# Relative values in tiles of 32 columns, softmax sums from a column of ones

## The diff under test

The relative-value tiles get half as many columns on both sides: a stationary tile holds 2 table rows (32 columns), the moving side 16 heads x 2 query rows (32 columns), and four tiles lie side by side. The results of one block of query rows fill one PSUM bank, in two halves of 8 steps. VectorE picks the wanted products of a half in one operation. The fold takes four stationary matrices of 32 columns and runs once for each block of rows. The row sums of the softmax are no longer accumulated by ScalarE's exponential: each head's values get a 17th column of ones, and the sum comes out of the product with the values; VectorE takes its reciprocal from `ap_t`. The spare PSUM place that the last steps used goes away.

```diff
-TILE = 4
+TILE = 2
 TILES = P // (TILE * DK)
 GROUP = TILES * TILE
 NG = P // GROUP
...
-        self.fold = sb("fold", [P, VPAD])
+        self.pick_mask = sb("pick_mask", [P, TILE])
+        self.fold = sb("fold", [P, TILES, VPAD])
...
             nc.gpsimd.memset(values[:], 0.0).then_inc(v_zeroed, 1)
+            pool.wait_ge(v_zeroed, 1)
+            nc.gpsimd.memset(values[:].rearrange("p b t (h d) -> p (b t h) d", d=VPAD)[:, :, DK:DK + 1], 1.0).then_inc(v_zeroed, 1)
...
-                nc.vector.tensor_reduce(shared.fold[:, 0:DK], identity[:].rearrange("p (k d) -> p d k", d=DK), AX.X, ALU.add).then_inc(fold_ready, 1)
+                for a in range(TILES):
+                    nc.vector.tensor_reduce(shared.fold[:, a, 0:DK],
+                                            identity[:, a * TILE * DK:(a + 1) * TILE * DK].rearrange("p (v d) -> p d v", d=DK), AX.X, ALU.add)
+                dve.wait_ge(mask_made, 3)
+                nc.vector.tensor_reduce(shared.pick_mask[:], shared.group_mask[:].rearrange("p a i -> p i a"), AX.X, ALU.add)
...
-        picked = sb("picked", [P, 2, H, 2, 4 * GROUP])
+        picked = sb("picked", [P, 2, H, NG, TILE])
...
-        ps_rel = ps("rel", [P, 2, 4, H, TILE])
+        ps_rel = ps("rel", [P, NG, H, TILE])
...
                         n = turn("o", lb)
-                        dve.wait_ge(exp_done, STEPS * b + H * (lb + 1))
-                        nc.vector.reciprocal(rinv[:, lb % 2], sums[:, lb % LBS]).then_inc(rinv_ready, 1)
+                        dve.wait_ge(o_psum, LBS * b + lb + 1)
+                        nc.vector.reciprocal(rinv[:, lb % 2], ps_t[:, n % 2].rearrange("p (h d) -> p h d", h=H)[:, :, DK]).then_inc(rinv_ready, 1)
...
-                    if w % 4 == 3 and there(w, first, last):
-
-                        m = w // 4
-                        dve.wait_ge(rel_psum, STEPS * b + 4 * (m + 1))
-                        need(dve, rel_folded, 2 * LBS * b + m // 2 - 1, 2 * LBS * least + m // 2 - 1)
-                        for a in range(TILES):
-                            ins = nc.vector.tensor_tensor(
-                                picked[:, m // 2 % 2, :, m % 2].rearrange("p h (g a i) -> p a g h i", a=TILES, i=TILE)[:, a], rel_at(m, last),
-                                group_mask[:, a].unsqueeze(1).unsqueeze(1).to_broadcast([P, 4, H, TILE]), ALU.mult)
-                        ins.then_inc(rel_picked, 1)
+                    if w % (NG // 2) == NG // 2 - 1 and there(w, first, last):
+
+                        lb, m = w // NG, w // (NG // 2)
+                        half = slice(m % 2 * NG // 2, (m % 2 + 1) * NG // 2)
+                        dve.wait_ge(rel_psum, STEPS * b + NG // 2 * (m + 1))
+                        need(dve, rel_folded, LBS * b + lb - 1, LBS * least + lb - 1)
+                        nc.vector.tensor_tensor(picked[:, lb % 2, :, half].rearrange("p h g i -> p g h i"), ps_rel[:, half],
+                                                pick_mask[:].unsqueeze(1).unsqueeze(1).to_broadcast([P, NG // 2, H, TILE]), ALU.mult).then_inc(rel_picked, 1)
...
-                        nc.scalar.activation(bias[:, place], bias[:, place], ACT.Exp, bias=low[:, place:place + 1],
-                                             scale=-1.0, accum_out=sums[:, lb, h:h + 1]).then_inc(exp_done, 1)
+                        nc.scalar.activation(bias[:, place], bias[:, place], ACT.Exp, bias=low[:, place:place + 1], scale=-1.0).then_inc(exp_done, 1)
...
-            def fold_rows(b, m):
-
-                x, part = m // 2 % 2, m % 2
-                pe.wait_ge(rel_picked, 4 * LBS * b + 2 * (m + 1))
-                for k in range(2):
-                    for j in range(4):
-                        out = ps_out[32 * j:32 * j + 32, k].rearrange("p (q x l) -> p q x l", q=2, x=2)[:, :, x, 64 * part:64 * part + 64]
-                        src = picked[:, m % 2].rearrange("p (q k j) a l -> p k j q (a l)", k=2, j=4)[:, k, j]
-                        ins = nc.tensor.matmul(out, fold[:], src, start=False, stop=(part == 1), skip_group_check=True, tile_position=(0, 32 * j))
+            def fold_rows(b, lb):
+
+                x = lb % 2
+                pe.wait_ge(rel_picked, 2 * (LBS * b + lb + 1))
+                for a in range(TILES):
+                    for k in range(2):
+                        for j in range(4):
+                            out = ps_out[32 * j:32 * j + 32, k].rearrange("p (q x g a i) -> p x a q g i", q=2, x=2, a=TILES, i=TILE)[:, x, a]
+                            src = picked[:, lb % 2].rearrange("p (q k j) g i -> p k j q g i", k=2, j=4)[:, k, j]
+                            ins = nc.tensor.matmul(out, fold[:, a], src, start=False, stop=(a == TILES - 1), skip_group_check=True,
+                                                   tile_position=(0, 32 * j))
                 ins.then_inc(rel_folded, 1)
...
-                        if g % 4 == 0:
-                            if alternates(m, last) and not alternates(m - 1, last):
-                                pe.wait_ge(s_added, B * STEPS)
-                            before = m - 2 if alternates(m, last) else m - 1
-                            need(pe, rel_picked, 4 * LBS * b + before + 1, 4 * LBS * least + before + 1)
+                        if w % (NG // 2) == 0:
+                            need(pe, rel_picked, 2 * LBS * b + m, 2 * LBS * least + m)
...
-                                ins = nc.tensor.matmul(rel_at(m, last)[rows, g % 4], rel_w[:, at:at + TILE].rearrange("p v d -> p (v d)"),
+                                ins = nc.tensor.matmul(ps_rel[rows, g], rel_w[:, at:at + TILE].rearrange("p v d -> p (v d)"),
                                                        probs_t[:, lb % 2, c, :, g * GROUP + a * TILE:g * GROUP + (a + 1) * TILE],
                                                        start=(c == chunks[0]), stop=(c == chunks[-1]), tile_position=(0, rows.start))
                         ins.then_inc(rel_psum, 1)
-                        if w % 8 == 1 and w % (2 * H) != 1:
-                            fold_rows(b, (w - 9) // 8)
+                        if w % (2 * H) == H + 1:
+                            fold_rows(b, w // H - 1)
```

More of the change, by code:

```diff
@@ L275, in keep_v @@
             def keep_v(b):
-                dve.wait_ge(v_zeroed, 1)
+                dve.wait_ge(v_zeroed, 2)
                 for i in range(2):
@@ L458, in attention_phase @@
         o_sb, identity, offs, bias, q_st, k_st = kept.o_sb, kept.identity, kept.offs, kept.bias, turned.q_st, turned.k_st
-        group_mask, fold, table, rel_w, last_v, values = (shared.group_mask, shared.fold, shared.table, shared.rel_w, shared.last_v,
-                                                          shared.values)
+        pick_mask, fold, table, rel_w, last_v, values = (shared.pick_mask, shared.fold, shared.table, shared.rel_w, shared.last_v,
+                                                         shared.values)
         carrier = sb("carrier", [P, 2])
@@ L463, in attention_phase @@
         warm = sb("warm", [P, 1])
-        sums = sb("sums", [P, LBS, H])
         rinv = sb("rinv", [P, 2, H])
         probs_t = sb("probs_t", [P, 2, NT, H, P])
-        picked = sb("picked", [P, 2, H, 2, 4 * GROUP])
+        picked = sb("picked", [P, 2, H, NG, TILE])
         out_t = sb("out_t", [P, 2, 4 * P])
@@ L510, in there @@
             return not (first and i < 0) and not (last and i >= 0)
[L512 to L520, removed]
         def row_half(h):
@@ L669, in body @@
                         n = turn("o", lb)
-                        dve.wait_ge(exp_done, STEPS * b + H * (lb + 1))
-                        nc.vector.reciprocal(rinv[:, lb % 2], sums[:, lb % LBS]).then_inc(rinv_ready, 1)
+                        dve.wait_ge(o_psum, LBS * b + lb + 1)
+                        nc.vector.reciprocal(rinv[:, lb % 2], ps_t[:, n % 2].rearrange("p (h d) -> p h d", h=H)[:, :, DK]).then_inc(rinv_ready, 1)
                         dve.wait_ge(rinv_ready, LBS * b + lb + 1)
-                        dve.wait_ge(o_psum, LBS * b + lb + 1)
                         need(dve, o_stored[lb % 2], 16 * (LBS // 2 * b + lb // 2), LBS // 2 * least + lb // 2)
@@ L692, in _ @@
         def _(act):
-            nc.scalar.activation(warm[:], fold[:, 0:1], ACT.Exp)
+            nc.scalar.activation(warm[:], fold[:, 0, 0:1], ACT.Exp)
             def body(b, first, last, least):
@@ L724, in body @@
                     if there(s, first, last):
-                        lb, h = s // H % LBS, s % H
                         act.wait_ge(s_added, STEPS * b + s + 1)
                         place = (STEPS * b + s) % BIAS_SLOTS
-                        nc.scalar.activation(bias[:, place], bias[:, place], ACT.Exp, bias=low[:, place:place + 1],
-                                             scale=-1.0, accum_out=sums[:, lb, h:h + 1]).then_inc(exp_done, 1)
+                        nc.scalar.activation(bias[:, place], bias[:, place], ACT.Exp, bias=low[:, place:place + 1], scale=-1.0).then_inc(exp_done, 1)
```

(6 more changed lines are left out.)

## What the kernel has to compute

```python
def _L0_attn_ref(x, Wq, bq, ..., relative_k, relative_v):   # L = 512, H = 16, dk = 16
    ...
    rel_pos = jnp.arange(L)[None, :] - jnp.arange(L)[:, None] + (MAX_LEN - 1)
    rel_k = relative_k[rel_pos]
    rel_v = relative_v[rel_pos]
    scale = 1.0 / np.sqrt(dk).astype(np.float32)
    scores = jnp.einsum('bhld,bhrd->bhlr', Q, K) * scale
    scores = scores + jnp.einsum('bhld,lrd->bhlr', Q, rel_k)
    attn = jax.nn.softmax(scores, axis=-1)
    out = jnp.einsum('bhlr,bhrd->bhld', attn, V)
    out = out + jnp.einsum('bhlr,lrd->bhld', attn, rel_v)
    ...
x = x + _L0_attn_ref(_layernorm(x, axis=-1), ...)
```

## The kernel as it stood

| | |
|---|---|
| time before, median of 3 runs | 475.81 us (475.75 to 477.49) |
| the profiled execution: its own time | 475.38 us |
| the profiled execution: span of the slowest core | 473.7 us |
| spans of the 8 cores | 460.1 to 473.7 us |
| TensorE (PE) busy | 407.7 us, 86% |
| VectorE (DVE) busy | 304.9 us, 64% |
| ScalarE (ACT) busy | 261.0 us, 55% |
| GpSimd (POOL) busy | 128.4 us, 27% |
| moved by DMA | 100.77 MB, mean 213 GB/s |

### One profiled run, no edit

One profiled execution on the slowest core, in us unless ns is written; L12 is line 12 of the kernel. 1 busy time (PEld: TensorE's weight loads), 2 busy tenths in 40 slices (PEclk: granted clock), 3 DMA queues, 4 the chain that ended last, 5 costly groups with the idle time before them and its releaser, 6 DMA issues. The chain is left out here.

```text
span 473.7 us, 11277 instructions; the slowest of 8 cores (460.1 to 473.7 us)
## 1 busy us (share of the span) xinstructions
PE 407.7 (86%) x4287; PEld 281.6 (59%) x4287; DVE 304.9 (64%) x778; ACT 261.0 (55%) x565; POOL 128.4 (27%) x186
## 2 busy tenths in 40 slices
PE   1294487978999996999999999999976969889897
PEld 1283143545666764666666666766665935476797
DVE  2573054766667774667786766887211899987782
ACT  3132575876767764777887767863005224654740
POOL 3000122132222222222232321330004824562440
PEclk9998555599999997999999999999985989999999
DMA  7998899899999989999899998893872000000002
GB/s 184 261 332 289 241 273 300 277 304 325 290 291 315 305 253 301 281 247 312 268 303 319 314 293 270 283 315 108 254 239 68 0 1 0 1 2 1 0 1 89
DMA packets 49702, 100.77 MB, mean 213 GB/s; under 512 B 7472, under 2 KB 19888, under 8 KB 49392
## 3 DMA queue, kind: packets, MB, share of 16 engines
q1 hardware_dynamic: 39632, 67.80, 42.4%
q0 software_dynamic: 10016, 32.25, 25.4%
HBM read 53.89 MB, written 45.88 MB: 211 GB/s over the span
## 5 line engine op out<-in xcount | busy, mean ns | idle before, releaser
L630 POOL DMA_DIRECT2D bias<-offset_scratch x128 | 68.8, 538 | 245.3 <-DMA offset_scratch<-offs 214.0
L653 DVE CUSTOM_DVE_ANT_0 bias<-ap_s,bias 128x512 f32<-128x512 f32 x128 | 87.9, 687 | 69.8 <-issue 61.9
L729 ACT ACTIVATE bias<-bias,a_low 128x512 f32<-128x512 f32 x128 | 92.4, 722 | 23.5 <-DVE a_low L653 22.8
L780 PE MATMUL ap_r<-table,q_st 64*128 64x320 f32 (+2 forms) x192 | 72.3, 429 | 25.4 <-DMA q_st<-q_scratch 10.7
L800 PE MATMUL ap_t<-identity,bias 128*128 128x128 f32 x512 | 91.7, 306 | 0.4 <-DVE a_probs_t L665 0.4
L665 DVE COPY a_probs_t<-ap_t 128x512 f32<-128x512 f32 x128 | 88.2, 689 | 5.7 <-PE ap_t L800 5.6
L856 PEld LDWEIGHTS ap_rel<-a_probs_t,rel_w 128*64 128x64 f32 x1792 | 62.4, 138 | 33.7 <-issue 31.1
L856 PE MATMUL ap_rel<-a_probs_t,rel_w 128*64 128x64 f32 x1792 | 78.5, 230 | 0.4 <-DVE a_picked L684 0.4
L800 PEld LDWEIGHTS ap_t<-identity,bias 128*128 128x128 f32 x512 | 58.6, 150 | 31.3 <-issue 22.6
L791 PE MATMUL ap_s<-k_st,q_st 64*128 64x512 f32 x128 | 69.1, 540 | 1.9 <-DVE a_low L653 1.9
L714 ACT ACTIVATE offs<-ap_r 128x640 f32<-128x640 f32 x64 | 45.0, 703 | 36.7 <-PE ap_r L780 27.6
(11 more groups left out here) (143 smaller groups left out, 550.1 us busy)
## 6 DMA issues: line engine op xcount, KB each, us to landing
offset_scratch<-offs SPq DMA_DIRECT2D x96, 320.0 KB, 5.7
bias<-offset_scratch POOLq DMA_DIRECT2D x96, 256.0 KB, 5.8
offset_scratch<-offs SPq DMA_DIRECT2D x32, 256.0 KB, 6.0
bias<-offset_scratch POOLq DMA_DIRECT2D x32, 192.0 KB, 6.3
rel_w<-in_table_v SPq DMA_DIRECT2D x8, 640.0 KB, 13.4
q_st<-q_scratch SPq DMA_DIRECT2D x32, 128.0 KB, 6.9
k_st<-k_scratch SPq DMA_DIRECT2D x32, 128.0 KB, 6.1
probs_t<-in_w SPq DMA_DIRECT2D x2, 1024.0 KB, 12.1
```

Source lines behind the costliest of these rows:

```text
L630: pool.dma_start(bias[:, (STEPS * b + load) % BIAS_SLOTS, 0:moved(load // H)], bass.AP(offset_dram.tensor, offset_dram.offset + i * P * RW ...
L653: nc.vector.tensor_tensor_reduce(out=bias[:, place], in0=ps_s[:], in1=bias[:, place], scale=1.0, scalar=NEG, op0=ALU.add, op1=ALU.min, acc ...
L729: nc.scalar.activation(bias[:, place], bias[:, place], ACT.Exp, bias=low[:, place:place + 1], scale=-1.0, accum_out=sums[:, lb, h:h + 1]). ...
L780: return nc.tensor.matmul(ps_r[:, part, 0:n], q_rows(r), table[row_half(h), at + part * n:at + (part + 1) * n], start=True, stop=True)
```

## On the chip

Slower: a run takes 1.9% more time than it did.

| | before | after |
|---|---|---|
| time, median | 475.78 us (474.51 to 477.49, 4 runs) | 489.98 us (482.73 to 490.09, 4 runs) |
| ratio | | 1.0194, 95% interval 1.0106 to 1.0282 |
| the profiled execution: its own time | 475.38 us | 482.73 us |
| median span of the 8 cores in it | 468.0 us | 477.7 us |
| TensorE (PE) busy | 407.7 us | 393.9 us |

What follows compares the result with a forecast made beforehand. TensorE was taken to bound the self-attention, at about 2.15 us a step. From 475.8 us, 10 us came off in some 100 steps and 8 us in the last 25, giving 458 us, range 443 to 483.

Steps and rivals of the forecast that it cites:

- The price of a small matmul: Relative values on TensorE: 32 columns in four groups cost about 11 ns a record, 0.33 us less in each step.
- The drain: Last 25 steps of the self-attention, which have no offsets: 0.33 us less each, -8 us.
- The steady stage: Some 100 self-attention steps with offsets: 0.1 us less in each, -10 us.
- the way of the offsets through DRAM: Self-attention offsets written to DRAM and read back: 13.5 us over 7 slots, 1.93 us a step.
- The rival that I priced: Small relative-value pairs have a floor: at 30 ns about 505 us, at 25 ns some 488 us; chance 0.2.
- The parts off the path: Self-attention: VectorE loses some 20 us of picking, ScalarE 24 us of accumulator reads; neither sets the end.

## Review

### Why the prediction was wrong

The forecast was 458 us; it came out at 489.98 us, a ratio of 1.0194 where about 0.96 was forecast.

**The main cause.** TensorE ran out of instructions. They come to it in packets of 16 KB, each with 128 matmul records and their weight loads. The halved tiles doubled the records of the relative values, and four column groups of 32 columns use up a record in about 13 ns where nothing stops it. In the profiled executions (482.73 against 475.38 us) the median core waited 28.7 us for instructions, instead of 1.3 us. Of the 146 such waits of over 0.3 us on the 8 cores, 145 ended 1.1 to 1.7 us after an instruction packet had landed. In the steady stage the waits took 17.8 us, and that used up what the array had gained (224.7 to 208.4 us busy): the stage took 231.0 us against 228.9. In the drain, the last 25 steps of relative values, they took 10.9 us instead of 1.3, and it got longer, 37.3 us instead of 27.9; that is nearly all of the 9.7 us between the median spans. With the offsets' transfers cut the waits of the steady stage were gone, and the change gained 26.4 us there.

**The price of a small matmul: near, in part by luck.** I reasoned that a record costs its streamed columns divided by the column groups, 11 ns for 32 columns in four. Undisturbed it was 13 ns (32 records in 0.41 us), and the undisturbed step fell from 2.20 to 1.89 us, 0.31 us less where I had said 0.33. But only 0.20 us of it came from the relative records (16 in 0.61 us, 32 in 0.41 us); the other 0.11 us came because they start sooner behind the product with the values, and of that I had no term. The rule doesn't hold for wider weights: 64 stationary and 32 moving columns in two groups cost 33 ns, where streaming alone would give about 22.

**The step that failed: pricing the array and not the stream of instructions.** I noted that the records double, and asked only whether the array has a floor for a pair. I argued from four matmuls that started within 20 ns (by the trace at 202.548 to 202.568 us) that they don't queue up for issue. That burst came from instructions that were already there; it says nothing of how fast a long run of them can be brought. The page had the number to look at: the instruction queue with 0.56 MB in 34 packets, to become 0.84 MB in 51.

**The drain: wrong in sign.** I counted 25 steps at 0.33 us less, -8 us, because no offsets hold TensorE there. It was +9.4 us. Three things stood against the term. The waits for instructions were 9.6 us longer. The term was too large in itself: the drain has only 304 relative records before the change, 12 a step, which kept the array busy for 11.1 us in the median core, and twice as many at 13 ns would save some 3 us (an estimate from these figures). And the clock fell: it was 0.82 of full speed in the drain against 0.95, the product with the values, unchanged, took 507 ns a record on core 6 against 389 ns on core 3 of before, and the busy time of TensorE went only from 21.4 to 20.5 us. Whether the instructions come too slowly there by themselves or are held up as in the steady stage is only half settled. The loads for the next phase fill the DMA engines for most of the drain (341 GB/s from 335 to 350 us on core 6), and cutting the offsets' transfers left them as they were, and the waits with them (11.7 us). The last stop, of 1.2 to 2.3 us on the 8 cores, came when they were over; no run took them away from the other stops. With half of the relative records left out, the drain was back at 28.5 us, with 5.9 us of waits.

**The steady stage: the limit was named, its size was off.** I put the way of the offsets through DRAM at 1.93 us a step and took 10 us of gain in 100 steps. It left none. With half of the relative records, so with the waits for instructions nearly gone (1.9 us), that stage still took 228.5 us, while VectorE waited 39.9 us in 200 for offsets. With the offsets' transfers cut to 192 KB a step, from 448 to 576 KB, the same change gained 26.4 us in the stage (220.8 to 194.4 us), and the kernel went from 463.27 to 441.9 us. So the data traffic takes the gain there, in two ways that come in turn: as late offsets, and as late instruction packets (17.8 us of waits for issue, none in the median core with the transfers cut). How the 26 us divide between the two was not measured.

**The rival that I priced: near the time, for another reason.** A floor of 25 ns for a pair would have given some 488 us, and 489.98 were measured. (At 30 ns, the 31 us more that I counted come to 507 us and not 505.) But the trace has pairs at 13 ns. The Trainium skill ("TensorE: Matmul & The Clock Gate", Back-to-back issue gap) gives a floor of about 25 ns between the starts of small matmuls; across four column groups the trace does not agree, and the time was lost in stops of up to 5.4 us, not spread over the pairs. With TensorE idle more, its granted clock also fell, over the whole span from 0.92 to 0.90 in the median core (steady stage 0.99 to 0.96, drain 0.95 to 0.82); how many us that cost was not isolated.

**The parts off the path: right.** With only the softmax sums moved to a column of ones the ratio was 1.0043 (0.9993 to 1.0092): no gain from 24 us less of ScalarE, and no harm that can be told from none. With only the tiles halved it was 1.0212 (1.0105 to 1.0319), the whole loss.

### What to carry to other kernels

When a change makes TensorE's instructions more and shorter, price four things: the array, the data beside it, the stream of instructions, and the clock. Take the size of the instruction queue from the page, divide it by the time in which the matmuls would run, and look for the stretches where nothing else holds TensorE, as the drain of a pipeline; a wait for "issue" in the middle of a group whose operands are there is the sign. Look also at what the DMA engines carry in those stretches, as the instruction packets use the same 16 engines. In this kernel's steady stage, with the DMA engines busy 90% of the time, the faster TensorE gained only after the traffic had been cut.

### What the runs showed of the hardware that I had not expected

- TensorE stops at the ends of 16 KB instruction packets, for up to 3.95 us on core 6 and 5.4 us on core 4, and goes on 1.1 to 1.7 us after the next packet has landed. It does so also with the data queues quiet: from 352 to 360 us nothing but instructions was moved on core 6, and it still waited 1.49 us at 359.80.
- Nearly the same volume of instructions (0.80 MB, not 0.84) starved nothing in the steady stage when each pair took 33 ns; it is the pace that counts.
- With the data traffic of the steady stage down from about 287 to 133 GB/s, the waits for instructions there went from 17.8 us to none at the same number of instructions; the median packet took about 1 us in either (0.97 and 1.11 us).
- Halving the moving columns alone, with 64 stationary columns in two groups, brought a record only from 38 to 33 ns (0.61 us for 16, 1.05 us for 32); the 32 weight loads took 1.01 of the 1.05 us, the 16 of before 0.55 of the 0.61 us.
- After the first stop in the drain of core 6 the granted clock, 1.00 until then, was 0.66, 0.80 and 0.50 in the next three stretches of 5 us.
